# A graph network's first weight product taken in quarters, with the rank sums inside it

## The edit

The factors of fold 0 are loaded as eight transfers of 256 KB, a pair for each quarter `k`, each pair with its own semaphore. Fold 0 runs `k` outermost and `u` innermost, over four PSUM banks at once, each quarter behind its own pair. The rank sums move from ahead of the fold to behind its first quarter. No sorting group is left inside fold 0; all move later in `AFTER` by two units, some to three after one unit.

```diff
-AFTER = (((), (), (0,), (1, 2, 3)), ((4, 5), (6, 7), (8, 9), (10,)), ((11, 12), (13, 14), (15, 16), (17, 18)),
-         ((19, 20), (21, 22), (23, 24), (25, 26)), ((27,), (), (), ()), ((), (), (), ()))
+AFTER = (((), (), (), ()), ((0, 1), (2, 3, 4), (5, 6, 7), (8, 9)), ((10, 11), (12, 13), (14, 15), (16, 17)),
+         ((18, 19), (20, 21), (22, 23), (24, 25)), ((26, 27), (), (), ()), ((), (), (), ()))
...
-            load_factors(0)
+            for k in range(K):
+                for part, w in enumerate((a["fold_a"], a["fold_b"])):
+                    sp.dma_start(plain[0][:, part, k], w[0][:, k * F:k * F + F]).then_inc(quarter_in[k], 16)
             load_factors(1)
...
-            pe.wait_ge(consts_ready, 5)
-            pe.wait_ge(counts_ready, 1)
-            pe.matmul(ps[0:EP, 0, RANK_AT:RANK_AT + C], before[0:EP, 0:EP], counts32[:], start=True, stop=True).then_inc(rank_mm, 1)
-            pe.matmul(ps[:, 0, TOTAL_AT:TOTAL_AT + C], ones32[0:EP, :], counts32[:], start=True, stop=True).then_inc(rank_mm, 1)
...
-                if m > 0:
-                    pe.wait_ge(fold_ev, (m - 1) * K + u + 1)
+                pe.wait_ge(fold_ev, (m - 1) * K + u + 1)
...
+            def ranks():
+                pe.wait_ge(consts_ready, 5)
+                pe.wait_ge(counts_ready, 1)
...
+            def first_fold():
+                for k in range(K):
+                    pe.wait_ge(quarter_in[k], 32)
+                    for u in range(K):
+                        mm = pe.matmul(ps[:, 1 + u], plain[0][:, 0, k, u * P:u * P + P], plain[0][:, 1, k],
+                                       start=k == 0, stop=k == K - 1)
+                        if k == K - 1:
+                            mm.then_inc(fold_mm, 1)
+                    if k == 0:
+                        ranks()
+
+            first_fold()
             pe.wait_ge(perm_zeroed, 2)
-            for m in range(FOLDS):
+            for m in range(1, FOLDS):
```

More of the change, by code:

```diff
@@ L417, in build @@
         weights_hi, weights_lo = sem("weights_hi"), sem("weights_lo")
+        quarter_in = [sem(f"quarter_in{k}") for k in range(K)]
         stage_in = [sem(f"stage_in{m}") for m in range(FOLDS)]
@@ L1116, in scatter @@
                 mm.then_inc(scat_mm, 1)
+            def ranks():
+                pe.wait_ge(consts_ready, 5)
+                pe.wait_ge(counts_ready, 1)
+                pe.matmul(ps[0:EP, 0, RANK_AT:RANK_AT + C], before[0:EP, 0:EP], counts32[:], start=True, stop=True).then_inc(rank_mm, 1)
+                pe.matmul(ps[:, 0, TOTAL_AT:TOTAL_AT + C], ones32[0:EP, :], counts32[:], start=True, stop=True).then_inc(rank_mm, 1)
+            def first_fold():
[9 more added lines that the diff above has]
+            first_fold()
             pe.wait_ge(perm_zeroed, 2)
-            for m in range(FOLDS):
+            for m in range(1, FOLDS):
                 for u in range(K):
```

## What the kernel has to compute

```python
def mean_agg(h, src, dst, n):
    s = segment_sum(h[src], dst, num_segments=n)
    deg = segment_sum(ones, dst, num_segments=n)
    return s / maximum(deg, 1.0)[:, None]
for l in range(3):
    fwd_neigh = mean_agg(h, src, dst, n) @ W_fwd[l].T
    bwd_neigh = mean_agg(h, dst, src, n) @ W_bwd[l].T
    cat = concatenate((h, fwd_neigh, bwd_neigh), axis=1)
    h = relu(cat @ W_self[l].T)
```

## Baseline

| what | value |
|---|---|
| median of 3 runs | 1191.53 us (1191.32 to 1192.52) |
| the profiled execution's own time | 1190.32 us |
| its span | 1188.5 us |
| mean granted TensorE clock | 0.991 |
| TensorE (PE) busy | 1153.4 us, 97% |
| VectorE (DVE) busy | 850.0 us, 72% |
| ScalarE (ACT) busy | 680.2 us, 57% |
| GpSimd (POOL) busy | 422.8 us, 36% |
| chain that ended last, TensorE's share | 91% |

### Its profile

The page is one execution under the profiler, slowest core; times in us unless marked ns, Lnnn a source line. Parts: engine busy times, 40 slices in busy tenths (PEclk is TensorE's granted clock), DMA queues, the critical chain, the costliest instruction groups (busy, mean ns, idle before and its releaser), DMA issues.

```text
span 1188.5 us, 20926 instructions
## 1 busy us (share of the span) xinstructions
PE 1153.4 (97%) x6268; PEld 969.4 (82%) x6268; DVE 850.0 (72%) x1479; ACT 680.2 (57%) x1351; POOL 422.8 (36%) x546
## 2 busy tenths in 40 slices
PE   6999899999999999999999999998899999999997
PEld 3678788888888888888888888886789888798786
DVE  8888677777777777777777777777977234175664
ACT  3576676676767667676766767674634223142352
POOL 2003465656656555555655555541500000001000
PEclk9999999999999999999999999998899999999999
DMA  8623522222222222222222222220101102022101
GB/s 262 265 101 138 209 84 71 86 71 86 77 76 88 69 86 70 87 75 79 82 73 86 68 87 71 84 76 27 45 1 45 63 21 85 0 72 71 45 1 45
DMA packets 26965, 95.86 MB, mean 81 GB/s; under 512 B 6533, under 2 KB 6783, under 8 KB 22578
## 3 DMA queue, kind: packets, MB, share of 16 engines
q0 software_dynamic: 18592, 54.42, 15.3%
q1 hardware_dynamic: 8208, 40.84, 9.7%
q10 hardware_dynamic: 130, 0.13, 0.0%
HBM read 86.52 MB, written 8.85 MB: 80 GB/s over the span
## 4 chain that ended last, share of the span: by engine, by line
PE 91%; DVE 5%; ACT 2%; issue 1%; DMA 0%; DVEq 0%
PE ps L1004 13%; PE ps L1006 12%; PE ps L1005 12%; PE ps L997 9%; PE ps L998 9%; PE ps L999 9%; PE ps L1050 4%; PE ps L1012 3%; PE ps L1011 3%; PE ps L1111 3%; PE ps L1110 3%; PE ps L1038 2%; PE ps L1115 2%; PE ps L1035 1%; PE ps L1247 1%
## 5 line engine op out<-in xcount | busy, mean ns | idle before, releaser
L1004 PE MATMUL ps<-we_hi,s_hi 128*128 128x512 f32 x664 | 267.2, 402 | 0.0
L1005 PE MATMUL ps<-we_lo,s_hi 128*128 128x512 f32 x664 | 259.8, 391 | 0.0
L1006 PE MATMUL ps<-we_hi,s_lo 128*128 128x512 f32 x664 | 259.7, 391 | 0.0
L577 POOL DMA_INDIRECT xg<-h_dram,node_picks x166 | 176.9, 1065 | 96.6 <-POOL node_picks L567 66.1
L718 ACT ACTIVATE m_hi<-msg 128x512 fp32r<-128x512 f32 x166 | 105.0, 632 | 158.0 <-DVE msg L1669 158.0
L571 POOL DMA_INDIRECT rbf<-in_edge,edge_picks x166 | 171.6, 1034 | 50.5 <-issue 32.0
L1674 DVE TENSOR_TENSOR m_lo<-msg,m_hi 128x512 fp32r<-128x512 f32 x166 | 114.9, 692 | 59.3 <-ACT m_hi L718 59.3
L1662 DVE TENSOR_TENSOR s_lo<-s,s_hi 128x1024 fp32r<-128x1024 f32 x83 | 101.7, 1226 | 76.5 <-ACT s_hi L712 76.5
L1006 PEld LDWEIGHTS ps<-we_hi,s_lo 128*128 128x128 f32 x664 | 124.7, 188 | 27.4
L1004 PEld LDWEIGHTS ps<-we_hi,s_hi 128*128 128x128 f32 x664 | 125.2, 189 | 21.1
L1005 PEld LDWEIGHTS ps<-we_lo,s_hi 128*128 128x128 f32 x664 | 125.4, 189 | 20.6
(11 more groups left out here) (301 smaller groups left out, 2556.2 us busy)
## 6 DMA issues: line engine op xcount, KB each, us to landing
fold_dram<-folded SPq DMA_DIRECT2D x6, 1024.0 KB, 4.7
wstage<-fold_dram SPq DMA_DIRECT2D x6, 1024.0 KB, 4.8
plain<-in_fold_a SPq DMA_DIRECT2D x3, 1024.0 KB, 9.5
plain<-in_fold_b SPq DMA_DIRECT2D x3, 1024.0 KB, 11.5
stage<-in_fold_a SPq DMA_DIRECT2D x3, 1024.0 KB, 17.0
stage<-in_fold_b SPq DMA_DIRECT2D x3, 1024.0 KB, 24.3
w_raw<-in_nodew SPq DMA_DIRECT2D x3, 1024.0 KB, 10.7
wstage<-in_selfw SPq DMA_DIRECT2D x3, 1024.0 KB, 5.1
```

The costliest lines, as they stand in the source:

```text
L577: pool.indirect_dma_start(xg[t.slot][:, j], None, h_dram, bass.IndirectOffsetOnAxis(ap=node_picks[t.slot][:, j:j + 1], axis=0)).then_inc(x ...
L1004: pe.matmul(outp, lh, rh, start=False, stop=False, skip_group_check=True)
L1005: pe.matmul(outp, lh, rl, start=False, stop=False, skip_group_check=True)
L1006: return pe.matmul(outp, ll, rh, start=False, stop=False, skip_group_check=True)
```

## On the chip

About level: a run takes 0.32% less time than it did.

The kernel takes 1187.53 us with the change (median of 20 runs, 1186.04 to 1192.55), beside 1191.91 us before (20 runs): a ratio of 0.9968, 95% interval 0.9960 to 0.9975, so about 4.4 us less. The profiled execution took 1186.93 us, 0.60 us under its median; its span is 1185.1 us, 3.4 us under that of before, whose profiled execution lay 1.59 us under its median.

A forecast was written before the change was run, and what follows sets the result against it. TensorE was taken to set the end, idle 9.52 us at the start. Gain 3.6 + 1.3 - 0.95, about 4 us, from 12 fast steps replacing 16 slow-started ones, gave 1187.6 us, range 1185.5 to 1190.5.

The forecast's parts named there:

- its mechanism: Opening of TensorE: a quarter of fold 0 moves into the 9.52 us idle while VectorE's counts hold back the rank sums.
- sum of 4 us: First fold on TensorE: 3.6 + 1.3 - 0.95, 12 fast steps from 11.3 us replacing 16 slow-started from 10.36 us.
- First product at 5.5 us: Opening: first quarter of both factors, 0.52 MB, lands 1.3 us after the edge lists at about 390 GB/s, plus latency.
- First quarter in 5 us: TensorE's opening: 3.63 us in stride plus 1.2 to 1.5 us slow start, ending near 10.5 us.
- The other twelve steps in stride: Rest of fold 0 after the rank sums, from 11.3 us: full pace, 10.4 to 10.9 us.
- The moved groups were taken as free: Sorting groups later in unit order: VectorE should still feed them, nothing else of the work changes; no cost in the sum.
- VectorE a microsecond late and still feeding: Sorting after the opening: rank sums end at 11.3 us, a microsecond later than before, yet VectorE should still feed the groups.
- Behind that the gain should survive: Turn to the edge stage: its chain of splits is released by the fold's products, so it comes earlier too; about 4 us.

## Looking back

### Why the prediction was right, and where its sum was off

The main cause is shown: without the quarter of the first fold that TensorE does while VectorE still counts, there is no gain. With the rank sums put back ahead of the fold and everything else of the change kept, the kernel took 1191.44 us, 0.9998 of before (interval 0.9989 to 1.0008), and the turn to the edge stage came 3.77 us later than with the change. The split of the loads is a condition of it: with the factors in two whole transfers the first product waited until 9.53 us instead of 6.06 us, and the kernel took 1191.12 us.

The forecast of 1187.6 us met the measured 1187.53 us, and its mechanism held. Its sum of 4 us was made of terms that are off in part:

- First product at 5.5 us, from the load rate of whole transfers: it came at 6.06 us. The quarters moved 261 to 322 GB/s at first, not 390, which fits a delay of that size.
- First quarter in 5 us: it took 5.94 us, so this term was undersized by 0.9 us. TensorE is slow on its first products after standing idle; with eleven extra products of ones run in the idle time the same quarter took 3.70 us. The prediction took the extra time, 1.2 to 1.5 us, from the kernel before. There the rise to full clock came at 13.38 us, 3.02 us into the fold and behind rank sums that had taken part of the slow time; with the change it came at 10.94 us, 4.88 us into the quarter, part of which is chance (3.53 us in another execution of the same opening). The rank sums took 0.36 us instead of 0.8 us, because they came behind the rise. Together they end at 12.36 us, not 11.3 us.
- The other twelve steps in stride, 10.4 to 10.9 us: 10.39 us. The first fold so ends 2.96 us earlier, not 4.
- The moved groups were taken as free. Moved alone, with nothing else changed, they brought the turn 0.86 us later, and the stretch from the first fold's end to the turn grew from 102.64 to 103.58 us, the size that it has with the change too (103.56 us). Of the 0.92 us that the change loses there, 0.77 us are two waits of TensorE: 0.42 us for a group that it had not waited for, and 0.35 us more for the split of the edge stage's first rows. So 2.04 of the 2.96 us reached the turn. Yet the later start of VectorE needs the move: with the groups from 10 on back at their old places TensorE waited 1.7 us for VectorE's groups instead of 0.4 us, and the kernel took 1190.30 us.
- VectorE a microsecond late and still feeding: it was 2.0 us late. Giving it the rank sums 2.0 us earlier moved nothing at the turn.
- "Behind that the gain should survive": yes for what reached the turn. In the six kernels with all groups moved, one of them with the old opening, the turn lay 103.56 to 103.62 us behind the first fold's end, wherever between 20.33 and 26.47 us that fold ended.

So the two traces hold 2.04 us at the turn where the medians differ by 4.38 us. The rest adds up as numbers: 1.11 us in the edge stage, 0.25 us behind it, and 0.99 us because the traced execution of before lay further under its median than that of the change. None of this is work that the change touches. The edge stage goes with the granted clock right behind the turn, which was lower in the execution of before. The windows view of TensorE there (stretch, length, busy and records, granted clock, DMA share, GB/s), before:

```profile
125.00:140.00 15.00, 12.32 (x62) 0.89 0.82 300
131.00:132.00 1.00, 1.00 (x6) 0.50 0.92 180
```

after:

```profile
125.00:140.00 15.00, 12.32 (x68) 1.00 0.96 352
```

and with the rank sums ahead of the fold:

```profile
125.00:140.00 15.00, 12.36 (x54) 0.77 0.70 255
```

The edge stages behind these took 709.72, 708.61 and 711.38 us: the same work, nearly the same two waits of TensorE just before (1.1 to 1.5 us and 2.6 to 2.7 us), and a stretch of the lower level (0.50, which is 1.2 GHz) of different length. All eight traces, of before, the change and the six experiments, fit this: 708.47 to 708.61 us in the four whose clock reads 1.00 there, 709.69 to 710.08 us in the three with 0.89, and 711.38 us in the one with 0.77. The slow opening varies as well: the same opening code took 5.94 us from its first product to the rank sums in one execution and 5.28 us in another, where the rise to full clock came 4.88 and 3.53 us into the quarter.

Such differences between executions are as large as the term in dispute, and each kernel has one trace. So where the medians' gain beyond 2.04 us comes from stays open. Beside the kernel with the rank sums put back the two agree better, 3.91 us in the medians and 3.77 us at the turn, but its traced execution had a late rise to full clock, at 14.99 us. The excess is not noise of the medians alone, since even the low end of their interval is 3.0 us; the traces don't show whether the change makes slow stretches rarer. The mechanism was foreseen, but the traces show half of its 4 us at the turn, so the closeness of the forecast to 0.1 us is luck.

### What to carry to other kernels

Look at what the busiest engine waits for at the very start: work whose data come early can go ahead of a wait that another engine sets, if its load is split so that the first piece lands early; here the split and the order were both needed. Then check the engine that is fed second: moving work earlier needs its partners moved too, and that can cost back part of it. When a change is worth a few microseconds, compare fixed marks in the traces, and learn from several executions how much slow openings and stretches of lower clock differ by chance before explaining the medians.

### What the runs showed of the hardware

After standing idle TensorE took 6.11, 5.84 and 5.44 us in three executions for eight records that take 3.60 us in stride and took 3.70 us behind a stretch of unrelated products. The granted clock in the windows of these stretches prints 1.00, but the trace's list of clocks has no entry for them; in the slowest one the records start 0.85 us apart from 7.08 us to 10.49 us and 0.43 us apart behind the first entry, which stands at 10.94 us. The Trainium skill's page "TensorE: Matmul & The Clock Gate", in its part on the clock gate, says that the array runs at half its clock by default and that activity releases it; the trace agrees, with 0.85 us against 0.43 us between the same records.

Eight transfers of 256 KB took the queue 0.36 to 0.48 us each to issue, so the last of them was issued at 4.81 us, and they moved 261 to 322 GB/s at first, where whole 1 MB transfers moved 389 to 393 GB/s; still the quarter landed 3.5 us ahead of the whole (6.06 against 9.53 us).
